# Layer 1 computed from the product of its two weight matrices, and two Toeplitz buffers used by turns in layer 0

### What does this kernel compute?

```python
def _L0_cond_ref(u, length, ...):              # u: (32, 64, 1024)
    u_m = u * mask[:, None, :]
    y = irfft(rfft(u_m, n=2 * L) * rfft(kernel, n=2 * L))[..., :L] + u_m * D[:, None]
    return y * mask[:, None, :]

def _L1_cond_ref(X, W, b, lora_A, lora_B, lora_ids):
    output = jnp.einsum('bsd,od->bso', X, W) + b
    A = lora_A[lora_ids]                        # (32, 1024, 16), one set for each sample
    Bm = lora_B[lora_ids]
    inter = jnp.einsum('bwr,bsw->bsr', A, X)
    return output + jnp.einsum('bsr,bwr->bsw', inter, Bm) * 2.0

def _L1_ffn_ref(x, W, b, A, Bmat, LiMEs):       # A: (1024, 32), Bmat: (32, 1024), LiMEs: (8, 32)
    H = jnp.einsum('btd,od->bto', x, W) + b
    z = jnp.einsum('btd,dr->btr', x, A)
    H_slice = H[:, 1::2, :8]; delta_slice = jnp.einsum('bar,er->bae', z[:, 1::2], LiMEs)
    logits = 0.5 * H_slice / max|H_slice| + 0.5 * delta_slice / max|delta_slice|
    probs = softmax(logits); weights = probs * sigmoid((probs - second largest) / 0.5), normalized
    p_mix = jnp.einsum('bte,er->btr', jnp.repeat(weights, 2, axis=1), LiMEs)
    return H + jnp.einsum('btr,ro->bto', z * p_mix, Bmat) * 0.5

x = x + _L0_ffn_ref(_L0_cond_ref(x, ...), ...)
x = x + _L1_ffn_ref(_L1_cond_ref(x, ...), ...)
```

### Which lines change?

In layer 0 a second Toeplitz buffer is added; even and odd steps use them by turns. SyncE issues the Toeplitz rows of a step whole, ahead of its codes, as soon as the convolution two steps back has ended.

In layer 1 the two matrices are multiplied with each other first, in plain float32 (M = W1ᵀ·W2ᵀ, 128 matmuls of 512 columns), and so is the first bias with the second matrix (16 matmuls). M is then split in high and low parts and applied once to each of the 16 token tiles. The second matrix, not the first, is transposed during the 17 tiles of layer 0; the first is loaded by columns and needs no transpose. Each chunk's lora_B rows are multiplied by W2ᵀ (64 matmuls of 512 columns in all), stored in memory, and read back as further rows under those of the expert matrix, so that one product of 64 rows adds LoRA and experts. The low-rank inputs of the gates come straight from x1 through A and eight rows of W2 folded with W1. The tiles of x1 are transposed between the matmuls of the fold. The products of 512-token chunks, the splits of W1 and of the chunks, and the transposes of lora_B go.

```diff
-        toe = r3[:, :].rearrange("p (h c) -> p h c", h=4)
+        toe = [r3[:, :].rearrange("p (h c) -> p h c", h=4), act0[:, 0:4, TC:TC + L]]
@@ arrival slots of the 16 tiles of x1
+        arrivals = [[] for _ in range(2 * KC + 2 * NCH)]
+        for i in range(NT):
+            arrivals[4 * i // 3 + 1 if i < 12 else 2 * KC + i - 12].append(i)
@@ sync
-            with sp.Fori(0, NQ) as q:
+            def rows_for(q):
                 sp.wait_ge(xm_done, q + 1)
...
+            def toeplitz_for(q, par):
+                sp.wait_ge(k_stored, 80)
+                sp.wait_ge(conv_done, q + 1)
+                for hh in range(4):
+                    sp.dma_start(toe[par][:, hh], toe_src[bass.ds(q, 1), :, hh]).then_inc(toe_in[par], 16)
+            def codes_for(q):
                 sp.wait_ge(lo_stored, 16)
...
                 sp.dma_start(lp, lp_src[bass.ds(q, 1)]).then_inc(lp_in, 16)
-                sp.wait_ge(k_stored, 80)
-                for part, sem_in, used in ((1, toe_hi_in, conv_hi), (0, toe_lo_in, conv_done)):
-                    sp.wait_ge(used, q + 1)
-                    for hh in range(4):
-                        sp.dma_start(toe[:, hh, 512 * part:512 * part + 512],
-                                     toe_src[bass.ds(q, 1), :, hh, 512 * part:512 * part + 512]).then_inc(sem_in, 16)
+            rows_for(0)
+            codes_for(0)
+            toeplitz_for(0, 0)
+            with sp.Fori(0, NQ // 2 - 1) as two:
+                for n in range(1, 3):
+                    rows_for(two * 2 + n)
+                    toeplitz_for(two * 2 + n, n % 2)
+                    codes_for(two * 2 + n)
...
+            sp.wait_ge(y_full, NS)
+            w1_cols = a["L1_cond_W"].rearrange("(k p) (n i) -> n p k i", p=P, i=P)
+            for n in range(KC):
+                sp.dma_start(w1n[:, n], w1_cols[n]).then_inc(w1n_in[n], 16)
...
             for c in range(NCH):
...
                 if c:
-                    sp.wait_ge(bt_full, 2 * c)
+                    sp.wait_ge(bw_full, 2 * c)
+                else:
+                    sp.wait_ge(b_full, 2)
                 for n in range(BC):
                     sp.dma_start(lbn[:, :, R0 * n:R0 * n + R0], lora_b[bass.ds(who[n], 1)]).then_inc(lbn_in, 16)
+                if c:
+                    bw_stored(c - 1)
@@ scalar
-                if i < 4:
-                    ac.wait_ge(x_used, 8 * NCH + 8)
+                    ac.wait_ge(bw_full, 2 * NCH)
...
+            def folded(n, half):
+                ac.wait_ge(m_full, 2 * n + half + 1)
+                ac.activation(m_hi[:, n, TC * half:TC * half + TC], ps[:, 2 * (n % 2) + half, :], ACT.Copy
+                              ).then_inc(m_round, 1)
@@ tensor
-            pe.sem_inc(conv_done, 1)
-            pe.sem_inc(conv_hi, 1)
+            pe.sem_inc(conv_done, 2)
...
-                        pe.wait_ge(toe_hi_in, q * 64 + 64)
-                    if u == 1:
-                        pe.wait_ge(toe_lo_in, q * 64 + 64)
+                        pe.wait_ge(toe_in[par], load * 64 + 64)
...
-            def product(bank, m, seq, split_wait):
-                for k in range(KC):
...
-                    for part, (w, x) in enumerate(((w_hi, x_hi), (w_hi, x_lo), (w_lo, x_hi))):
-                        mm = pe.matmul(ps[:, bank, :], w[:, k, P * m:P * m + P], x[:, k], start=(k == 0 and part == 0),
-                                       stop=False)
...
+            def bias_rows():
...
+                for half in range(2):
+                    for k in range(KC):
+                        mm = pe.matmul(ps[:, 6 + half, :], b1_cols[:, k], w2t[:, k, TC * half:TC * half + TC],
+                                       start=(k == 0), stop=(k == KC - 1))
+                    mm.then_inc(b_full, 1)
+            def folded(n):
+                pe.wait_ge(w1n_in[n], 16)
+                if n >= 2:
+                    pe.wait_ge(m_rest, 2 * n - 2)
+                for half in range(2):
+                    for k in range(KC):
+                        if k == 4:
+                            for i in arrivals[2 * n + half]:
+                                x1_turned(i)
+                        mm = pe.matmul(ps[:, 2 * (n % 2) + half, :], w1n[:, n, k], w2t[:, k, TC * half:TC * half + TC],
+                                       start=(k == 0), stop=(k == KC - 1))
...
+                for k in range(KC):
+                    mw = pe.matmul(ps[:, 7, (R1_ + E) * n:(R1_ + E) * n + R1_ + E], w1n[:, n, k], aw[:, k],
+                                   start=(k == 0), stop=(k == KC - 1), skip_group_check=True)
+                mw.then_inc(m_full, 1)
+            def low_rank(c):
+                bank = 2 * ((c + 1) % 2)
+                pe.wait_ge(in_done, 2 * c + 2)
+                pe.wait_ge(bg_done, c + 1)
...
+            def lora_folded(c, between):
+                for half in range(2):
+                    for k in range(KC):
+                        if k == 4:
+                            for i in arrivals[2 * KC + 2 * c + half]:
+                                x1_turned(i)
+                        if (half, k) in between:
+                            between[half, k]()
+                        mm = pe.matmul(ps[:, 2 * (c % 2) + half, :], lbn[:, k], w2t[:, k, TC * half:TC * half + TC],
+                                       start=(k == 0), stop=(k == KC - 1))
+                    mm.then_inc(bw_full, 1)
...
+            for n in range(KC):
+                folded(n)
+            for c in range(NCH):
+                inner(c)
+                slices(c)
+                low_rank(c)
+                lora_folded(c, {(0, 4): logits, (1, 2): largest} if c == NCH - 1 else {})
```

More of the change, by code:

```diff
@@ L410, in _ @@
+            sp.wait_ge(in_full, 2 * NCH)
+            sp.wait_ge(bw_full, 2 * NCH)
+            for n in range(2):
+                for par in range(2):
+                    sp.dma_start(extra[n][64 * par + 32:64 * par + 64, :], a["L1_ffn_Bmat"]).then_inc(bm_in, 16)
+            sp.wait_ge(bw_out, 16 * NCH)
+            extra_rows(0)
+            extra_rows(1)
             o_rows = out.rearrange("b h l -> (b h) l").rearrange("(i p) l -> i p l", p=P)
@@ L412, in _ @@
             for i in range(4):
-                sp.wait_ge(w2_full, 2 * (i + 4) + 2)
+                if i == 0:
+                    sp.wait_ge(x1_full, 2 * NT)
+                    sp.wait_ge(x1_b2, NT)
+                if i >= 2:
+                    sp.wait_ge(x1_out[i - 2], 16 * (NT // 2))
                 sp.dma_start(rows[i], x1_of[i]).then_inc(rows_in[i], 16)
+            for n in range(2):
+                sp.wait_ge(e_full, 2 * n + 2)
+                extra_rows(n + 2)
             for i in range(NT):
@@ L420, in _ @@
                     sp.dma_start(rows[i % 4], x1_of[i + 4]).then_inc(rows_in[i % 4], 16)
+                if i >= 5 and i % 2 and i + 3 < NT:
+                    extra_rows((i + 3) // 2)
             for i in range(4):
@@ new lines, in folded @@
+            def folded(n, half):
+                ac.wait_ge(m_full, 2 * n + half + 1)
+                ac.activation(m_hi[:, n, TC * half:TC * half + TC], ps[:, 2 * (n % 2) + half, :], ACT.Copy
+                              ).then_inc(m_round, 1)
+            ac.wait_ge(zb_full, 1)
+            for par in range(2):
+                at = slice(64 * par + 32, 64 * par + 64)
+                ac.activation(zb[at], ps[at, 4, 0:1], ACT.Copy)
+            for g in range(4):
+                at = slice(32 * g, 32 * g + E)
+                ins = ac.activation(hb[at], ps[at, 5, 0:1], ACT.Identity, bias=hbias[at])
@@ new lines, in _ @@
+            ins.then_inc(zb_ready, 1)
+            for n in range(KC):
+                for half in range(2):
+                    for i in arrivals[2 * n + half]:
+                        x1_columns(i, 4)
+                    folded(n, half)
+            ac.wait_ge(m_full, 2 * KC)
+            ac.activation(wg.rearrange("p k e -> p (k e)"), ps[:, 7, 0:KC * (R1_ + E)], ACT.Copy).then_inc(wg_ready, 1)
+            for c in range(NCH):
+                ac.wait_ge(bg_full, c + 1)
+                for par in range(2):
+                    at = slice(64 * par, 64 * par + 32)
+                    ins = ac.activation(bg[at, 2 * c:2 * c + 2].rearrange("p n e -> p (n e)"),
+                                        ps[at, 2 * ((c + 1) % 2) + 1, 0:80], ACT.Copy)
+                ins.then_inc(bg_done, 1)
+                ac.wait_ge(z_full, c + 1)
+                for pair in range(2):
+                    for par in range(2):
+                        at = slice(64 * par + 32, 64 * par + 64)
+                        ac.activation(iz[at, 2 * c + pair], ps[at, 6 + pair, 0:P], ACT.Identity, bias=zb[at])
@@ L740, in _ @@
+                for half in range(2):
+                    for i in arrivals[2 * KC + 2 * c + half]:
+                        x1_columns(i, 4)
+                    if c and not half:
+                        ac.wait_ge(bw_out, 16 * c)
+                    ac.wait_ge(bw_full, 2 * c + half + 1)
```

(146 more changed lines are left out.)

380 lines of the change are left out of this document (130 added, 250 removed).

### What did one profiled run look like?

One profiled execution on the slowest core, in us unless ns is written; L12 is line 12 of the kernel. 1 busy time (PEld: TensorE's weight loads), 2 busy tenths in 40 slices (PEclk: granted clock), 3 DMA queues, 4 the chain that ended last, 5 costly groups with the idle time before them and its releaser, 6 DMA issues.

```text
span 1315.3 us, 24808 instructions
## 1 busy us (share of the span) xinstructions
PE 1099.9 (84%) x8801; PEld 803.7 (61%) x8801; DVE 622.3 (47%) x1318; ACT 296.6 (23%) x731; POOL 295.5 (22%) x242
## 2 busy tenths in 40 slices
PE   0016888888888988877999997399999999999998
PEld 0004555555555555546888886377777777767776
DVE  6983768766776777776111223433131214221211
ACT  3292112211111111224111102223232323100000
POOL 6741543433443443420000201220101000000000
PEclk9997989988888988898999999599999999989999
DMA  6124445654444444523224322783645012052211
GB/s 114 52 83 106 133 135 166 185 148 135 131 136 142 131 141 143 152 88 97 93 100 143 114 97 99 210 198 92 163 89 168 17 49 81 8 165 84 80 64 48
DMA packets 160297, 150.62 MB, mean 115 GB/s; under 512 B 102506, under 2 KB 122346, under 8 KB 160114
## 3 DMA queue, kind: packets, MB, share of 16 engines
q1 hardware_dynamic: 144786, 115.31, 31.4%
q0 software_dynamic: 9600, 34.08, 7.9%
q10 hardware_dynamic: 5856, 0.44, 0.3%
HBM read 112.66 MB, written 37.13 MB: 114 GB/s over the span
## 4 chain that ended last, share of the span: by engine, by line
PE 62%; DMA 14%; SPq 8%; DVE 8%; issue 4%; ACT 3%; ACTq 1%; POOL 0%; DVEq 0%; POOLq 0%
PE ps L1039 14%; PE ps L949 13%; PE ps L917 11%; DMA ruv<-k_pad 9%; PE ps L832 6%; PE ps L808 6%; SPq L337 4%; DMA ruv<-x_sorted 3%; SPq L326 3%; PE ps L1049 2%; DVE act L1282 2%; PE ps L1012 2%; PE ps L886 1%; ACT w L584 1%; ACT w L591 1%
## 5 line engine op out<-in xcount | busy, mean ns | idle before, releaser
L1256 DVE COPY_PREDICATED ps<-w,ps 128x384 f32<-128x384 uint8 (+7 forms) x768 | 213.1, 325 | 137.1 <-PE ps L808 128.4
L808 PEld LDWEIGHTS ps<-ruv,act 128*128 128x128 bf16 x3072 | 197.5, 103 | 121.0 <-issue 75.2
L808 PE MATMUL ps<-ruv,act 128*128 128x136 bf16 x3072 | 226.7, 232 | 21.5 <-ACT w L607 20.8
L832 PE MATMUL ps<-ruv,w 128*32 128x512 f32 (+3 forms) x1536 | 171.0, 542 | 48.6 <-DMA ruv<-k_pad 48.4
L486 POOL TENSOR_TENSOR ruv<-w,cst 128x408 bf16<-128x408 bf16 x128 | 127.1, 1015 | 282.4 <-PE ps L808 203.0
L949 PE MATMUL ps<-hi_lo 128*128 128x512 f32 x512 | 163.3, 400 | 0.0
L917 PE MATMUL ps<-wq_hi,xs_hl 128*128 (+1 forms) x544 | 153.2, 396 | 1.7 <-DVE xs_hl L1305 1.6
L607 ACT ACTIVATE w<-ps 128x48 f32 (+3 forms) x384 | 59.5, 206 | 385.0 <-DVE ps L1256 385.0
L1039 PE MATMUL ps<-hi_lo 128*128 128x512 f32 x512 | 143.2, 396 | 0.0
L917 PEld LDWEIGHTS ps<-wq_hi,xs_hl 128*128 128x128 f32 x544 | 101.0, 189 | 22.3 <-issue 2.5
L1039 PEld LDWEIGHTS ps<-hi_lo 128*128 128x128 f32 x512 | 95.5, 189 | 29.7 <-issue 10.3
(11 more groups left out here) (212 smaller groups left out, 1117.4 us busy)
## 6 DMA issues: line engine op xcount, KB each, us to landing
ruv<-k_pad SPq DMA_DIRECT2D x128, 256.0 KB, 5.2
act<-code_lo SPq DMA_DIRECT2D x128, 128.0 KB
ruv<-x_sorted SPq DMA_DIRECT2D x17, 512.0 KB, 5.2
y_slots<-ruv SPq DMA_DIRECT2D x17, 512.0 KB, 4.6
w<-in_x SPq DMA_DIRECT2D x64, 128.0 KB, 5.4
ruv<-in_x POOLq DMA_DIRECT2D x16, 512.0 KB, 4.0
x_rows<-ruv POOLq DMA_DIRECT2D x16, 512.0 KB, 6.2
ruv<-in_L_cond_W SPq DMA_DIRECT2D x8, 512.0 KB, 4.4
```

The costliest lines, as they stand in the source:

```text
L808: mm = pe.matmul(ps[:, 2 + 2 * j + g, at:at + A17 * 8], oh[pr % 2][:, g, k * P:k * P + P], lb[pr % 2][:, g, part].rearrange("p o a -> p (o ...
L832: mm = pe.matmul(ps[32 * hh:32 * hh + 32, bank, lo - 512 * bank:512], ut[:, j, 32 * hh:32 * hh + 32], toe[:, hh, lo - P * j:512 * bank + 5 ...
L1256: ve.copy_predicated(rows[:, :, :, 0:w], m.unsqueeze(3).broadcast_to([P, 2, 8 * (end - first), w]), rows[:, :, :, w:2 * w]).then_inc(mux[s ...
```

### What were the times without the change?

| | |
|---|---|
| median of three runs | 1312.58 us (1310.94 to 1318.24) |
| the profiled execution's own time | 1316.97 us |
| its span | 1315.3 us |
| TensorE matmul busy | 1099.9 us (84%) |
| VectorE busy | 622.3 us (47%) |
| ScalarE busy | 296.6 us (23%) |
| GpSimd busy | 295.5 us (22%) |
| mean granted TensorE clock | 0.941 |
| chain that ended last, by engine | PE 62%, DMA 14%, SyncE's queue 8%, VectorE 8%, issue 4%, ScalarE 3% |

### What was predicted before the run?

The prediction took TensorE to set the time in both places changed. From 1312.6 us it subtracted 65 for layer 0's loop and 16 net for layer 1, giving 1231 us, range 1202 to 1262.

### Did it help?

Change in run time: -5.9%.

The changed kernel takes 1237.68 us, median of four runs (1233.19 to 1237.83), against 1314.31 us before in the same comparison; the ratio is 0.9408, 95% interval 0.9372 to 0.9443. The prediction was 1231 us, 1202 to 1262.

A forecast was written before the change was run, and what follows sets the result against it.

The forecast's parts named there:

- Wait and half clock together: Layer 0's loop: removing about 2.4 us of waiting and 2.9 us of half-speed work gains at most 5.3 us a step.
- The discount for VectorE: Layer 0's loop: VectorE's 21.1 us a step leaves little slack, so 4.3 us a step is counted of at most 5.3.
- The 65 us counted for the loop: Layer 0's loop: 4.3 us saved a step over fifteen steps, 65 us in all.
- a fifteenth step: Layer 0's loop: the saving of 4.3 us a step was counted over fifteen steps; the window profiled held fourteen.
- Layer 1's net of 16 us: Layer 1: TensorE work 19 us less, about 33 us of early gap used, costs given back; net 16 us saved.
- The gap at the start: Start of layer 1: of 39.5 us with TensorE busy for 10.66, about 33 us would be filled by bias work and fold.
- pacing by the arriving tiles of x1: Layer 1's fold: arrivals of x1 tiles would set the pace and give back 6 us.
- Bias columns: Layer 1: the bias columns would give back 5 us.
- Slow clock at the start: Start of layer 1: TensorE's slow clock would give back 4 us.
- The wait for lora_B: Layer 1's chunks: three chunks' loads begin when the previous fold ends; 3 to 4 us each should show, 10 in all.
- The last stage: Last stage of the kernel: it would keep its work, with no saving counted.
- Plain float32 against the split product: Layer 1: 208 plain matmuls at about 0.86 us, 179 us, replace 256 split triples of 24 records per 5.49 us, 176 us.

### Why was the prediction right, and which terms were off?

The prediction was 1231 us, 1202 to 1262; measured were 1237.68 us against 1314.31 before, ratio 0.9408 (0.9372 to 0.9443). It had the main cause and most of its size. Of the smaller terms several missed, in the loop and in layer 1, and that the total came out so near is partly luck, as they cancelled in part.

**The main cause: the second Toeplitz buffer in layer 0's loop.** With this part of the change alone, put into the kernel before, the time was 1245.63 us, where the kernel before took 1303.08 and the whole change 1232.66. That is 57.5 of 70.4 us, four fifths. With one buffer put back in the changed kernel it took 1297.49 us, 0.998 of the kernel before. What the buffer does is give a load a whole step to land: TensorE's waits for Toeplitz rows went from 48.4 us in 24 stops to one of 12.6 us in the first step. With one buffer but the same large transfers, issued when the previous convolution had ended, the kernel took 1320.59 us (one run) and TensorE waited 69.2 us for rows. The loads of the changed kernel also go out ahead of the codes; what that order adds was not measured by itself.

**Wait and half clock together, counted as at most 5.3 us a step, 2.4 of wait and 2.9 of half-speed work.** Both parts came out near that. Over fourteen steps the traces have 343.3 us instead of 414.1, 5.05 us a step less: TensorE is idle for 35.0 us less, 2.5 a step, and busy for 35.7 us less, 2.55 a step, with as many records. The granted clock of these steps went from 0.91 to 1.00, and eight convolution records behind the former wait from 1.93 to 1.06 us, a factor of 1.8, near that between the two levels 1.2 and 2.4 GHz. That the idle time brings the low clock was tested by filling the wait in the kernel before with 2.3 us of small matmuls: the clock rose to 0.98 and the kernel got faster by 1.2% (interval 0.4 to 2.0%) with more work in it. In three of its fourteen steps a stop of 1.47 to 1.79 us was left, and behind each of them eight records took 1.94 us; the other eleven steps were 2 to 5 us shorter than these. The Trainium skill, page "TensorE: Matmul & The Clock Gate", section "HAM oscillation — how this bites in real kernels", describes this pattern, a wait for a transfer between groups of matmuls after which the next group starts at the low clock. The trace agrees with the pattern, 1.93 us against 1.06, though behind shorter waits: the page's example has waits of 3 to 5 us, and here 2.36 us in the kernel before and 1.5 to 1.8 us in the filled one were enough.

**The discount for VectorE was wrong.** The prediction took one of the 5.3 us off, because VectorE's 21.1 us of work a step would leave little slack. VectorE went from 72% to 86% busy, 296.0 of 343.3 us, but no stop of TensorE grew: the one that is left in a step stood at 20.2 us in 15 stops, and at 20.8 us in 16 before. VectorE isn't out of the way there. TensorE waits for ScalarE's copies and these for VectorE's last selections, so VectorE is on the path through this stop, before and after. The 65 us counted for the loop lie near the 68.5 us that the traces have up to the end of the tiles because misses offset each other: fourteen steps gave 70.7, all that comes behind them only 1.2, where a fifteenth step had been counted, and the first step, in which the whole load has to land before the first product, lost 3.5. The timed gain of the buffer alone is 57.5. The kernel before is the unsteady side of that, with 1289.86 to 1320.15 us over 13 runs of one comparison.

**Layer 1's net of 16 us.** Measured, between the kernel with the buffer alone and the changed kernel on one chip: 13.0 us. The traces of the two comparisons have 9.3 and 13.2. By terms:

- The gap at the start was rightly expected to be hidden. In the kernel with the buffer alone TensorE is busy for 5.88 of the first 33.4 us, clock 0.57; in the changed kernel it stands idle for 3.1 us before the bias products.
- Six us for pacing by the arriving tiles of x1 were counted and none came: from 764.90 to 901.00 TensorE is busy for 136.10 of 136.10 us. The twelve tiles transposed in this stretch lie 7.7 to 16.4 us apart, and none was waited for.
- Bias columns were counted as 5 us and with their wait took 2.7. Slow clock at the start was counted as 4 and took about 2: 15.67 us for 16 bias products of 0.86 each. In the first trace of the changed kernel the first twelve products of the fold took 12.27 us, where two other traces of the same code have 10.57, so there it came to 3.6.
- The wait for lora_B was counted as 10 us, "3 to 4 should show each time". It was the largest miss: with these loads left out for the last three chunks the kernel took 1215.60 us instead of 1232.66, 17.1 us. The stops for them were 5.93, 3.81 and 3.25 us, 13.0 in all. So the first was longer than counted, its eight issues took 10.97 us where the two others took 6.32 and 5.85, and the sum had nothing for the slow products behind such a stop, as 5.08 us for eight records that take 3.63 otherwise. The kernel without these loads has their traffic removed as well; how much that gives wasn't separated.
- The last stage was to keep its work and took 214.7 us instead of 218.0. The logits, about 1.4 us of it, had moved into the last chunk's fold; the rest wasn't traced.
- The 17 tiles before layer 1, held to be untouched, took 218.4 instead of 215.6 us. The swapped transposes in them aren't the cause: from the first product of the tiles on, the kernel with the buffer alone, which keeps the old ones, took 215.2 us, the changed kernel 214.8 and the kernel before 212.0. In the changed kernel TensorE waited 11.5 us there for the sorted rows of x, in the kernel before 9.2.

**Plain float32 against the split product.** The prediction put 208 plain matmuls at 0.86 us each against 256 triples, 768 matmuls of 0.229 us each, 179 against 176 us, so that the algebra alone saves little. The trace bears the price out: eight records, four matmuls, take 3.44 us back to back. The Trainium skill, page "FP8 and Floating Point Precision", section "TensorE Precision Notes", has true float32 as four passes through the array; 0.86 us is 3.8 times 0.229, which nearly agrees. Multiplying the two matrices first removed a pass over the tokens, but by this count the price of plain float32 took nearly all of it back, and what is left of the rewrite is mostly the hidden gap less the lora_B waits.

### What carries over to other kernels?

When TensorE stops for the same load in every step, price the stop as the wait and the half-speed work behind it, and give the load a second buffer before anything else: here one more buffer of 2 MB was worth four times a rewritten layer. Look next for the loads that a rewrite has newly tied to the end of a long stage, as lora_B here: 17 us went with three such loads. And when the runs of the kernel before scatter by more than the effect that is asked for, as here by 30 us, compare variants with each other and stage by stage in the traces.

### What did the runs show of the hardware beyond what was expected?

- In the kernel with the filled wait, stops of 1.47, 1.69 and 1.79 us for Toeplitz rows were each followed by eight convolution records at half speed (1.94 us), while the stop of 1.35 us a step for ScalarE's copies was followed by records at full clock. The work around the two kinds of stop differs too, so this doesn't show that the length alone decides.
- The eight loads of 64 KB each, in 64-byte pieces, took 10.97, 6.32 and 5.85 us to issue from SyncE's queue in three chunks of one execution.
- Over fourteen steps of the loop as many TensorE records (4231 and 4232) were busy for 358.93 us at a mean granted clock of 0.91 and for 323.20 us at 1.00.
